# Layer 0 of a four-layer model between two scans: a third depthwise tap on TensorE, the left branch beside the scan, stores by chunk, another order on every queue

## The chip, the cores and the metric

One core of one Trainium2 chip runs the whole program. The metric is the device time of one execution in microseconds (us). Engines are named as the profile names them: PE is TensorE, DVE is VectorE, ACT is ScalarE, POOL is GpSimd, SP is SyncE, which issues the DMAs of this layer.

## What is computed

Four layers run one after the other. The change touches layer 0 alone, a block with a two-dimensional selective scan. Cut to what matters:

```python
left, right = jnp.split(x, 2, axis=-1)                 # x: 4 images, 64 x 64, 128 channels
right = _silu(_bn(_conv1x1(right, cv1_w), ...))
xh, z = jnp.split(einsum('bhwd,ed->bhwe', right, in_proj_w), 2, axis=-1)
xh = _silu(depthwise_3x3(xh, dw_w) + dw_b)             # nine taps, one weight per channel
# four directions k: row order, column order, and both reversed
x_dbl = x_proj_w[k] @ xs[k]                            # 4 rows for dt, 16 for B, 16 for C
delta = jax.nn.softplus(dt_w[k] @ dt + dt_b)
h = exp(delta * A) * h + (delta * u) * B               # along 4096 places
y = sum(h * C) + D * xs[k]
yc = layernorm(y0 + y2 + y1 + y3) * _silu(z)
xr = _silu(_bn(_conv1x1(yc @ out_proj_w, cv_w), ...))
l = _silu(bn(_conv1x1(left, cv2_w)))                   # the left branch
l = relu(bn(conv3x3(l, c1_w))); l = relu(bn(conv3x3(l, c2_w))); l = relu(_conv1x1(l, c3_w))
out = _silu(_bn(_conv1x1(concat(l, xr), cv3_w), ...)) + x
```

## The kernel before

All of layer 0 is float32 with channels on the 128 partitions. `Fori(0, NB)` runs the four images one after the other. The engines' programs are written out by hand, each in its own order, and meet only at counting semaphores: `wait_ge(name, n)` holds an engine's queue until `name` has reached `n`. An engine does its instructions strictly in the order written, so what stands behind a waiting one waits too. SP's queue of DMA issues works the same way.

One image has three parts.

**The head.** PE projects the right half of the channels (`right`, `in_xh`), ACT writes the result into the padded image `PH` (`take_xh`). The depthwise convolution goes by eight chunks `j` of 512 places: PE does the last `DWPE` taps as matmuls with diagonal weights (`depthwise(j)`, L469), DVE the other `DWV = 9 - DWPE` one by one as scalar_tensor_tensor (L1013), ACT the SiLU into `XH` (row order) and `XC` (column order) (`take_dw`, L682 and L683). POOL scales the left branch (`norm0`, L942). For the first step ACT works out the softplus in seven activations (`argument` L695 to `positive` L703), POOL adds its parts (`small` L911, `big` L916, `delta` L922) and multiplies by u (`delta_u` L927). `delta` is split in three bfloat16 parts HI, MID, LO (`high_part` L731, `middle`, `low_part`), which SP stacks in `S` (`stack`, L270, four DMAs of 64 KB each), and `delta * u` goes to DRAM and comes back as broadcasts of eight channels to 128 partitions (`load_dub`, L280, 512 KB each, a ring `DUB` of `DRING = 4`). `store_xh` (L285) and the copies of L305 put both orders of u in DRAM, `U[1]` (L303) is a copy inside SBUF.

**The scan.** 16 steps `s` (4 chunks `c` of 1024 places, 4 directions `k`), each of 16 units `n` of 8 channels by 16 states. For each unit PE spreads delta (`delta`, L396) into PSUM, ACT takes `exp_a` (L747) there, POOL makes `delta u B` (`times_b`, L931) from a broadcast, DVE scans (L1041) and multiplies by C (L1047), ACT keeps the end of the state (`keep_end`, L760), and PE sums over states (`add_y`, L426). Units 2 and 13 have their product with C on POOL (`times_c`, L935). In the same step the engines prepare the next one: ACT's seven activations, POOL's `small`, `big`, `delta` after `times_b` of units 8 and 9, then ACT's `high_part`. The 3x3 convolutions of the left branch (`conv`, L455) go partly before the scan, partly in units 13 to 15 of the first steps (`beside`, `c3`).

**The tail.** After the last step (`take_y`, L765): PE projects z (`in_z`, L591), ACT takes its SiLU (L868). The layer norm goes in two groups of four chunks: DVE adds `YA` and `YB` (L1056), PE centres (L597), ACT squares (L873), PE averages (L601), ACT takes Ln and Exp (L877, L880), DVE does two scalar_tensor_tensor (L1064, L1068). Then `xr` (L607), `take_xr` (L886), the output projection (L614, L893) and the residual (L1076). ACT holds one table set at a time: `EXP_LN` or `SILU` (`preload_act_table_set`, an ACT_TABLE_LOAD).

## Time and profile before

| | |
|---|---|
| median of 3 runs | 6773.99 us (6765.21 to 6788.72) |
| the profiled execution's own time | 6765.78 us |
| span of its trace | 6764.0 us |
| DVE busy | 5203.2 us (77%) |
| PE busy | 4847.8 us (72%) |
| POOL busy | 4108.7 us (61%) |
| ACT busy | 3587.5 us (53%) |

The span is what the trace covers from its first to its last instruction; about 2 us lie around it. The time of the profiled execution is inside the range of the runs, 8.2 us under their median. Layer 0 takes the first 4201 us of the span: the first image's scan starts at 94.4 us, the others' at 1142.3, 2189.7 and 3233.9 us. Shares are means over four layers with different limits, so what a stage is worth is read in that stage. The second image's head (from 1067 us) and the first image's tail (1012 to 1064 us) stand for the four.

### The profile page before, as it was taken

Reading aid. Unit: us, or ns where it says so; the run is one execution under the profiler, and the core shown is the slowest. Engines: PE = TensorE matmul, PEld = TensorE weight load, DVE = VectorE, ACT = ScalarE, POOL = GpSimd, SP = SyncE. Lnnn points to the kernel's source line nnn. Section 1 sums busy time; section 2 is a strip of 40 time slices with the busy share of each in tenths; the row PEclk is TensorE's granted clock in tenths of the full one; section 3 lists DMA queues with packets and bytes.
Section 4 is the critical chain, followed back from the end, with each engine's and each line's share of the span. In section 5 each row is a group of like instructions: output and inputs, shape, how many; then the busy total and the mean of one; then the engine's idle time right before and its main releaser. Section 6 shows DMA issues by size and latency. Waiting matters only on the chain. (4 is left out here: it accounts for less than half of the span.)

```text
span 6764.0 us, 67310 instructions
## 1 busy us (share of the span) xinstructions
PE 4847.8 (72%) x17476; PEld 1922.5 (28%) x17540; DVE 5203.2 (77%) x4716; ACT 3587.5 (53%) x6165; POOL 4108.7 (61%) x2187
## 2 busy tenths in 40 slices
PE   6666656666656666666566665877779889989987
PEld 2221112221112221112121111435444443344435
DVE  7999996999996999997899997454556552289952
ACT  5665656666656666665666664455541136522252
POOL 5988873888982988983798993231005530067720
PEclk8887778887878888888888787888889999999998
DMA  5777763777772777772777774000000000000006
GB/s 159 183 178 179 180 159 106 182 182 181 183 179 92 187 176 181 181 176 86 197 182 179 182 179 144 4 0 8 0 7 1 0 10 0 0 1 0 0 3 250
DMA packets 218590, 757.10 MB, mean 112 GB/s; under 512 B 32640, under 2 KB 33024, under 8 KB 211072
## 3 DMA queue, kind: packets, MB, share of 16 engines
q1 hardware_dynamic: 217984, 753.19, 43.1%
q8 instruction: 119, 1.95, 0.1%
q14 instruction: 231, 1.89, 0.1%
q10 hardware_dynamic: 256, 0.07, 0.0%
HBM read 633.46 MB, written 67.11 MB: 104 GB/s over the span
## 5 line engine op out<-in xcount | busy, mean ns | idle before, releaser
L931 POOL TENSOR_TENSOR l_R<-l_R 128x1024 f32<-128x1024 f32 x1024 | 2391.0, 2354 | 332.4 <-DMA l_R<-l_du 296.2
L1041 DVE TENSOR_TENSOR_SCAN l_PS<-l_PS,l_HL,l_R 128x1024 f32<-128x1024 f32 x896 | 2107.5, 2352 | 192.8 <-ACT l_PS L747 117.3
L396 PE MATMUL l_PS<-l_S,l_SEL 96*128 96x512 bf16 x2048 | 757.2, 459 | 1383.8 <-ACT l_HL L760 1237.3
L747 ACT ACTIVATE l_PS<-l_PS,l_A 128x512 f32<-128x512 f32 x2048 | 1266.8, 657 | 881.3 <-PE l_PS L396 881.3
L1047 DVE TENSOR_TENSOR l_R<-l_PS,l_R 128x1024 f32<-128x1024 f32 x896 | 1097.5, 1225 | 31.0
L396 PEld LDWEIGHTS l_PS<-l_S,l_SEL 96*128 96x128 bf16 x2048 | 137.9, 103 | 2173.0 <-ACT l_HL L760 1907.4
L426 PE MATMUL l_PS<-l_R,l_W 128*32 128x512 f32 x4096 | 611.8, 724 | 19.8 <-DVE l_R L1047 19.8
L367 PE MATMUL l_PS<-l_R,l_W 128*128 128x512 f32 x1024 | 582.8, 698 | 12.3 <-ACT l_MID L735 9.6
L2104 POOL TENSOR_TENSOR l3a_H<-l3a_SQ 128x512 f32<-128x512 f32 x128 | 276.2, 2158 | 459.2 <-DVE l3a_SQ L2204 459.2
L1791 POOL TENSOR_TENSOR l2f_H<-l2f_PR 128x512 f32<-128x512 f32 x128 | 161.7, 1264 | 581.4 <-DVE l2f_PR L1874 575.6
L760 ACT COPY l_HL<-l_PS 128x1 f32<-128x1 f32 x896 | 144.3, 161 | 461.6 <-DVE l_R L1047 459.6
L935 POOL TENSOR_TENSOR l_R<-l_R 128x1024 f32<-128x1024 f32 x128 | 300.6, 2349 | 99.5 <-ACT l_HL L760 99.1
L2080 ACT ACTIVATE l3a_RST<-l3a_PS 128x512 f32<-128x512 f32 x256 | 152.8, 597 | 390.8 <-PE l3a_PS L2014 380.8
L1041 DVE TENSOR_TENSOR_SCAN l_R<-l_PS,l_HL,l_R 128x1024 f32<-128x1024 f32 x128 | 299.7, 2342 | 1.0 <-ACT l_HL L760 1.0
L367 PEld LDWEIGHTS l_PS<-l_R,l_W 128*128 128x128 f32 x1024 | 233.3, 228 | 231.9 <-issue 190.3
L2021 PE MATMUL l3a_PS<-l3a_SC,l3a_W 128*128 128x512 f32 x512 | 244.7, 600 | 17.0 <-DVE l3a_SC L2198 14.7
L2014 PE MATMUL l3a_PS<-l3a_W,l3a_XS 128*128 128x512 f32 x512 | 247.8, 608 | 0.7 <-DVE l3a_RT L2138 0.7
L1747 PE MATMUL l2f_PS<-l2f_W,l2f_XN 128*128 128x512 f32 x512 | 247.1, 607 | 0.0
L1874 DVE TENSOR_TENSOR l2f_PR<-l2f_PS,l2f_GATE 128x1024 f32<-128x1024 f32 x128 | 156.7, 1224 | 116.3 <-PE l2f_PS L1747 114.7
L1301 POOL TENSOR_TENSOR l_AB<-l_T,l_SG 128x256 f32<-128x256 f32 x128 | 93.1, 727 | 249.4 <-ACT l_SG L1259 241.4
L1994 PE MATMUL l3a_PS<-l3a_XN,l3a_W 128*128 x512 | 241.0, 611 | 4.0 <-DVE l3a_XN L1122 4.0
L426 PEld LDWEIGHTS l_PS<-l_R,l_W 128*32 128x32 f32 x4096 | 121.1, 124 | 367.6 <-issue 366.4
...
## 6 DMA issues: line engine op xcount, KB each, us to landing
l_R<-l_du SPq DMA_DIRECT2D x1024, 512.0 KB, 6.4
...
```

The lines of the kernel that those rows point to most:

```text
L367: ins = nc.tensor.matmul(PS[:, out + h, :], weights, tile[:, h * CH:(h + 1) * CH], start=start, stop=stop)
L396: nc.tensor.matmul(PS[:, 2 * (n % 2) + h, :], SEL[0:96, r * P:(r + 1) * P], S[:, k % 2, q, h * CH:(h + 1) * CH], start=True, stop=True).th ...
L426: ins = nc.tensor.matmul(PS[32 * q:32 * q + 32, Y_BANK + h, :], w("sum8", 32 * r, 32), HC[n % HCRING][:, h * CH:(h + 1) * CH], start=m == ...
L747: ins = nc.scalar.activation(bank, bank, ACT.Exp, scale=A[:, k * NG + g:k * NG + g + 1])
L931: nc.gpsimd.tensor_tensor(DBU[n % BRING], DUB[n % DRING], BB[k % 2], ALU.mult).then_inc(dbu_up, 1)
L935: nc.gpsimd.tensor_tensor(HC[n % HCRING], HC[n % HCRING], CB[k % 2], ALU.mult).then_inc(hp_up, 1)
L1041: nc.vector.tensor_tensor_scan(to[:, ::turn], h[:, ::turn], DBU[n % BRING][:, ::turn], HL[:, k * NG + g:k * NG + g + 1], ALU.mult, ALU.add ...
L1047: nc.vector.tensor_tensor(HC[n % HCRING], h, CB[k % 2], ALU.mult).then_inc(hc_up, 1)
L1747: ins = nc.tensor.matmul(PS[:, (t % 2) * 2 + half, :], tile(t), w("experts", half * CH, CH), start=True, stop=True)
L2014: nc.tensor.matmul(PS[:, half, :], XS[:, t // 4 % 2, (t % 4) * P:(t % 4 + 1) * P], w("v", half * CH, CH), start=True, stop=True).then_inc( ...
L2021: ins = nc.tensor.matmul(PS[:, W_BANK[t % 2] + half, :], w("downto" if t % 2 else "upto"), V[:, t % 2, 4 * half:4 * half + 4, :].rearrange ...
L2104: nc.gpsimd.tensor_tensor(H1[:, :, :], Y[:, 0:4, :], Y[:, 4:8, :], ALU.add).then_inc(h1_up, 1)
```

## The change

- `DWPE` is 3: PE does three taps of nine, DVE six. Chunks 0 to 2 use other PSUM banks for them (`dw_bank`).
- PE and ACT start the depthwise convolution before the whole image is projected: `in_xh`, `take_xh` and `depthwise(0)` come ahead of `right(2)`. `left` comes after `depthwise(3)`.
- The first step's `small`, `big`, `delta` are DVE's, between chunks 4 and 5.
- The convolutions `c1` of the left branch leave the head. All four parts stand beside steps 0 to 3, `c2` beside steps 4 to 7 (before 2 to 5), `c3` beside 5 to 8 (before 3 to 6).
- ACT does `high_part`, `middle`, `low_part` earlier among the `take_dw`, and four of eight `begin_ya` after the first two `exp_a`.
- SP sends one broadcast ahead of the LO parts and three behind them, all four ahead of the stores of `XH` 1 to 3 and `XC`; two stores of `XC` come inside the first step. The scan waits for each chunk's store by itself (`xh_out[n]`, `xc_out[n]`).
- In the tail, the projection of z comes last, the table sets change once, PE centres the second group before the first is finished (banks 4 to 7), and DVE does its eight additions in one go.
- The SILU set is loaded once ahead of the loop over images.

```diff
-DWPE = 2
+DWPE = 3
...
+                sp.wait_ge(dw_up, b * NCH + 2)
                 store_xh(0)
-                store_xh(1)
...
                 sp.wait_ge(du_out, (s0 + 2) * 16)
-                for n in range(DRING - 1):
-                    load_dub(0, n)
+                load_dub(0, 0)
                 sp.wait_ge(lo_up, s0 + 2)
                 stack(2, LO, 0)
+                for n in range(1, DRING):
+                    load_dub(0, n)
+                sp.wait_ge(dw_up, b * NCH + 4)
+                store_xh(1)
+                sp.wait_ge(dw_up, b * NCH + 6)
+                store_xh(2)
                 sp.wait_ge(dw_up, (b + 1) * NCH)
-                store_xh(2)
+                sp.dma_start(U[1], XC[:, 0:CL]).then_inc(u_in[1], 16)
                 store_xh(3)
-                sp.dma_start(U[1], XC[:, 0:CL]).then_inc(u_in[1], 16)
-                for c in range(NC):
...
+                store_xc(0)
+                store_xc(1)
...
-                                sp.wait_ge(xc_out if k else xh_out, (b + 1) * NC * 16)
+                                sp.wait_ge((xc_out if k else xh_out)[3], (b + 1) * 16)
...
+                        if (nd < NG or not last) and not (first and n == 0):
...
+                        if first and n in (1, 2):
+                            store_xc(n + 1)
...
-                    if st < 2:
-                        ins = conv(P1, w("c1"), 2 + st, F_BANK, taps)
+                    if st < 4:
+                        pe.wait_ge(bn0_up, (b + 1) * NGR)
+                        ins = conv(P1, w("c1"), st, F_BANK, taps)
...
-                for g in (0, 1, 2):
-                    right(g)
+                right(0)
+                right(1)
                 in_xh(0)
+                depthwise(0)
+                in_xh(1)
+                depthwise(1)
+                right(2)
+                depthwise(2)
                 right(3)
-                in_xh(1)
-                depthwise(0)
+                in_xh(2)
+                in_xh(3)
+                depthwise(3)
                 left(0)
                 left(1)
-                in_xh(2)
-                depthwise(1)
+                depthwise(4)
                 left(2)
                 left(3)
-                in_xh(3)
-                depthwise(2)
                 pe.wait_ge(dw_up, b * NCH + 2)
+                pe.wait_ge(dw_acc, (b * NCH + 2) * DWV + 1)
                 halves(WDT[:, 0:P], XH[:, 0:CL]).then_inc(arg_mm, 1)
-                depthwise(3)
-                c1(0)
+                depthwise(5)
                 pe.wait_ge(xb_up, s0 + 1)
                 rows_b(0, XH[:, 0:CL])
-                depthwise(4)
-                depthwise(5)
+                depthwise(6)
                 pe.wait_ge(bb_up, s0 + 1)
                 rows_c(0, XH[:, 0:CL])
-                depthwise(6)
-                c1(1)
                 depthwise(7)
...
-                pe.wait_ge(c1_up, b * NGR + 4)
+                pe.wait_ge(l_up, (b + 1) * NGR + 2)
...
-                for g in range(NGR):
-                    for odd in range(2):
-                        pe.wait_ge(z_up, (b * NGR + g) * 2 + odd + 1)
-                        nc.tensor.matmul(PS[:, odd, :], w("in_z", odd * P, P), AB[:, 1 - odd, g * CH:(g + 1) * CH],
-                                         start=True, stop=True).then_inc(z_mm, 1)
-                pe.wait_ge(z_up, (b + 1) * NCH + 2)
...
-                for g in range(2):
...
+                centred(0)
+                meaned(0)
+                centred(1)
+                meaned(1)
+                for n in range(NCH):
+                    in_z(n)
...
-                    pe.wait_ge(ln_dve, (b + 1) * 16)
+                    pe.wait_ge(z_up, (b + 1) * NCH + 2)
+                    pe.wait_ge(ln_dve, b * 16 + 8 + 2 * g + 2)
...
-                act.wait_ge(bn0_up, (b + 1) * NGR)
+                act.wait_ge(bn0_up, b * NGR + 2)
...
+                act.wait_ge(bn0_up, (b + 1) * NGR)
                 take_c(0, s0)
+                high_part(s0)
+                take_dw(4)
                 begin_ya(0)
-                take_c1(0, 2)
-                take_dw(4)
+                middle(s0)
+                take_dw(5)
                 begin_ya(1)
-                high_part(s0)
+                low_part(s0)
+                take_dw(6)
                 begin_ya(2)
-                take_dw(5)
-                middle(s0)
                 begin_ya(3)
-                take_c1(1, 3)
-                take_dw(6)
-                low_part(s0)
-                begin_ya(4)
-                begin_ya(5)
-                begin_ya(6)
                 take_dw(7)
...
-                begin_ya(7)
                 exp_a(0, 0, b * UNITS)
                 exp_a(0, 1, b * UNITS + 1)
+                for j in range(4, NCH):
+                    begin_ya(j)
...
-                nc.scalar.preload_act_table_set(SILU)
-                act.wait_ge(x_out, (b * NGR + 1) * 16)
-                for g in range(NGR):
-                    for odd in range(2):
-                        act.wait_ge(z_mm, (b * NGR + g) * 2 + odd + 1)
-                        nc.scalar.activation(parity(Z, g, odd), rows(PS[:, odd, :]), ACT.Silu).then_inc(z_up, 1)
-                nc.scalar.preload_act_table_set(EXP_LN)
...
                 nc.scalar.preload_act_table_set(SILU)
+                act.wait_ge(x_out, (b * NGR + 1) * 16)
+                for n in range(NCH):
+                    g, odd = divmod(n, 2)
+                    act.wait_ge(z_mm, b * NCH + n + 1)
+                    nc.scalar.activation(parity(Z, g, odd), rows(PS[:, n % 4, :]), ACT.Silu).then_inc(z_up, 1)
...
                 pool.wait_ge(bn0_up, (b + 1) * NGR)
-                small(s0)
-                big(s0)
-                delta(s0)
                 delta_u(XH[:, 0:CL], s0)
...
+                    if j == 4:
+
+                        t0 = b * STEPS
+                        dve.wait_ge(tm_up, t0 + 1)
+                        nc.vector.tensor_tensor(TE, TE, TU, ALU.add).then_inc(small_up, 1)
+                        dve.wait_ge(rl_up, t0 + 1)
+                        dve.wait_ge(ln_up, t0 + 1)
+                        nc.vector.tensor_tensor(TX, TX, TL, ALU.add).then_inc(big_up, 1)
+                        dve.wait_ge(small_up, t0 + 1)
+                        dve.wait_ge(big_up, t0 + 1)
+                        dve.wait_ge(lo_up, t0 + 1)
+                        nc.vector.tensor_tensor(DL, TX, TE, ALU.add).then_inc(dl_up, 1)
...
-                        if first and n in (0, 4):
-                            dve.wait_ge(xc_out if n else xh_out, (b + 1) * NC * 16)
+                        if first and n < NC:
+                            dve.wait_ge(xh_out[n], (b + 1) * 16)
+                            dve.wait_ge(ya_up, b * NCH + 2 * n + 2)
+                        if first and NC <= n < 2 * NC:
+                            dve.wait_ge(xc_out[n - NC], (b + 1) * 16)
...
+                for j in range(NCH):
+                    yj = YA[:, j * CH:(j + 1) * CH]
+                    nc.vector.tensor_tensor(rows(yj), rows(yj), YBv[:, j * ROWS:(j + 1) * ROWS, :],
+                                            ALU.add).then_inc(ln_dve, 1)
+                for j in range(NCH):
+                    g, i = divmod(j, 4)
+                    dve.wait_ge(ln_act, b * 24 + g * 12 + 4 + 2 * i + 2)
+                    dve.wait_ge(ln_pe, b * 16 + g * 8 + 4 + i + 1)
+                    nc.vector.scalar_tensor_tensor(YA[:, j * CH:(j + 1) * CH], PS[:, j, :], w("ln_g"),
+                                                   H[:, (4 + i) * CH:(5 + i) * CH], ALU.mult,
+                                                   ALU.mult).then_inc(ln_w, 1)
+                for j in range(NCH):
+                    yj = YA[:, j * CH:(j + 1) * CH]
+                    dve.wait_ge(ln_w, b * 8 + j + 1)
+                    dve.wait_ge(z_up, b * NCH + j // 2 * 2 + 4)
+                    nc.vector.scalar_tensor_tensor(yj, yj, w("ln_b"), Z[:, j * CH:(j + 1) * CH], ALU.add,
+                                                   ALU.mult).then_inc(ln_dve, 1)
```


On SP's queue, from the first broadcasts (L280 before, L284 after) to the first load of u (L266, L270); L285/L289 are stores of `XH`, L305/L313 stores of `XC`, L303/L309 the copy to `U[1]`. Before:

```order
L280 DMA l_R<-l_du 128x1x1024 x3
L270 DMA l_S<-l_LO 32x1024 x4
L300 ISA
L285 DMA l_u<-l_R 128x1024 x2
L303 DMA l_R<-l_R 128x1024
L305 DMA l_u<-l_R 128x1024 x4
L333 ISA
L280 DMA l_R<-l_du 128x1x1024
L314 ISA
L266 DMA l_R<-l_u 128x1024
```

After:

```order
L284 DMA l_R<-l_du 128x1x1024
L274 DMA l_S<-l_LO 32x1024 x4
L284 DMA l_R<-l_du 128x1x1024 x3
L304 REGISTER_ALU
L289 DMA l_u<-l_R 128x1024
L306 REGISTER_ALU
L289 DMA l_u<-l_R 128x1024
L308 ISA
L309 DMA l_R<-l_R 128x1024
L289 DMA l_u<-l_R 128x1024
L313 DMA l_u<-l_R 128x1024 x2
```

All four broadcasts now stand ahead of every store but that of `XH` 0; before, the fourth stood behind seven copies of 512 KB.

On POOL's queue before, from `norm0` on (L910 to L922 are `small`, `big`, `delta`, L927 is `delta_u`):

```order
L950 REGISTER_ALU
L910 ISA
L911 TENSOR_TENSOR l_R<-l_R 128x1024
L916 TENSOR_TENSOR l_R<-l_R 128x1024
L922 TENSOR_TENSOR l_R<-l_R 128x1024
L925 REGISTER_ALU
L926 REGISTER_ALU
L927 TENSOR_TENSOR l_R<-l_R 128x1024
```

On DVE's queue after, between the last tap of chunk 4 and the first of chunk 5 (L1049, L1052, L1056 are the same three additions):

```order
L1039 SCALAR_TENSOR_TENSOR l_R<-l_R,l_W 128x512
L1048 ISA
L1049 TENSOR_TENSOR l_R<-l_R 128x1024
L1052 TENSOR_TENSOR l_R<-l_R 128x1024
L1056 TENSOR_TENSOR l_R<-l_R 128x1024
L1034 REGISTER_ALU
L1039 SCALAR_TENSOR_TENSOR l_R<-l_R,l_W,l_PS 128x512
```

The three additions have moved from POOL, where they stood alone, into DVE's queue, where the taps of chunks 5 to 7 stand behind them.

On ACT's queue in the tail, from the last `take_y` on (L868/L906 SiLU of z, L873/L892 squares, L877/L896 Ln, L880/L899 Exp). Before:

```order
L765 COPY l_YB<-l_PS 128x1024
L863 ACT_TABLE_LOAD
L864 REGISTER_ALU
L868 ACTIVATE l_R<-l_PS 128x8x64 x8
L869 ACT_TABLE_LOAD
L873 ACTIVATE l_R<-l_PS 128x512 x4
L877 ACTIVATE l_R<-l_PS,l_W 128x512
L879 ISA
L880 ACTIVATE l_R<-l_R 128x512
```

After, the same place, and then the end of the layer norm:

```order
L795 COPY l_YB<-l_PS 128x1024
L892 ACTIVATE l_R<-l_PS 128x512 x4
L896 ACTIVATE l_R<-l_PS,l_W 128x512
L898 ISA
L899 ACTIVATE l_R<-l_R 128x512
```

```order
L899 ACTIVATE l_R<-l_R 128x512
L901 ACT_TABLE_LOAD
L902 REGISTER_ALU
L906 ACTIVATE l_R<-l_PS 128x8x64 x8
L911 ACTIVATE l_AB<-l_PS,l_W 64x512 x4
```

Two table loads and the eight SiLU of z have left the place ahead of the squares; one load and the SiLU stand behind the norm now.

## Rows read from the trace of the kernel before

**Rows 1.** the page: DVE's products with C (count, busy us, mean ns, idle)
```profile
L1047 DVE TENSOR_TENSOR l_R<-l_PS,l_R 128x1024 f32<-128x1024 f32 x896 | 1097.5, 1225 | 31.0
```

**Rows 2.** by stretch: us; PE, PEld, DVE, ACT, POOL busy (count); PEclk, DMA, GB/s
```profile
1142.30:1205.90 63.60, 36.51 (x113) 12.33 (x115) 54.17 (x31) 32.27 (x58) 47.76 (x21) 0.74 0.81 207
1432.00:1489.00 57.00, 38.38 (x135) 11.68 (x136) 53.54 (x31) 36.72 (x64) 50.84 (x23) 0.85 0.75 182
1603.00:1660.00 57.00, 34.62 (x125) 10.35 (x126) 53.71 (x31) 34.02 (x61) 50.38 (x23) 0.80 0.74 179
```

**Rows 3.** DVE timeline, first step, second image: start, us, operation [idle before <-releaser]
```profile
1142.30 2.36 DVE L1041 TENSOR_TENSOR_SCAN l_PS<-l_PS,l_HL,l_R 128x1024 f32<-128x1024 f32 x1 [5.98 <-ACT l_PS L747]
...
1157.55 2.36 DVE L1041 TENSOR_TENSOR_SCAN l_PS<-l_PS,l_HL,l_R 128x1024 f32<-128x1024 f32 x1 [0.28 <-ACT l_HL L760]
...
1181.95 2.36 DVE L1041 TENSOR_TENSOR_SCAN l_PS<-l_PS,l_HL,l_R 128x1024 f32<-128x1024 f32 x1 [2.91 <-ACT l_HL L760]
```

**Rows 4.** timeline of ACT, tail of the first image
```profile
1020.72 1.28 ACT L869 ACT_TABLE_LOAD   x1
1022.02 0.60 ACT L873 ACTIVATE l_R<-l_PS 128x512 f32<-128x512 f32 x1
...
1025.35 0.69 ACT L877 ACTIVATE l_R<-l_PS,l_W 128x512 f32<-128x512 f32 x1 [0.26 <-PE l_PS L601]
...
1026.61 0.67 ACT L877 ACTIVATE l_R<-l_PS,l_W 128x512 f32<-128x512 f32 x1
...
1050.43 3.27 ACT L886 ACTIVATE l_AB<-l_PS,l_W 64x512 f32<-64x512 f32 x4 [2.99 <-PE l_PS L607]
```

**Rows 5.** timeline of PE, same tail
```profile
1024.30 3.60 PE L601 MATMUL l_PS<-l_R,l_W 128*128 128x512 f32 x8
1033.62 6.57 PE L597 MATMUL l_PS<-l_YA,l_W 128*128 128x512 f32 x8 [5.72 <-DVE l_YA L1056]
...
1048.41 1.98 PE L607 MATMUL l_PS<-l_YA,l_WCV 128*64 128x512 f32 x4 [4.79 <-DVE l_YA L1068]
```

**Rows 6.** timeline of DVE, same tail
```profile
1012.53 3.94 DVE L1056 TENSOR_TENSOR l_YA<-l_YA,l_YB 128x512 f32<-128x512 f32 x4 [4.88 <-ACT l_YB L765]
```

**Rows 7.** by stretch, PEclk (granted clock) third from the right
```profile
1048.40:1053.00 4.60, 4.59 (x9) 1.27 (x10) 0.00 (x0) 2.39 (x4) 0.00 (x0) 0.50 0.00 0
...
1119.00:1129.00 10.00, 6.86 (x17) 2.32 (x16) 9.61 (x14) 7.80 (x12) 0.00 (x0) 1.00 0.32 98
...
1139.00:1142.30 3.30, 1.88 (x4) 0.43 (x4) 0.00 (x0) 3.25 (x6) 1.76 (x1) 0.50 1.01 406
```

**Rows 8.** timeline of DVE, depthwise taps of the second image
```profile
1078.45 0.75 DVE L1013 SCALAR_TENSOR_TENSOR l_R<-l_R,l_W,l_PS 128x512 f32<-128x512 f32 x1 [8.23 <-PE l_PS L469]
...
1100.33 4.69 DVE L1013 SCALAR_TENSOR_TENSOR l_R<-l_R,l_W 128x512 f32<-128x512 f32 x6
...
1108.84 9.13 DVE L1013 SCALAR_TENSOR_TENSOR l_R<-l_R,l_W 128x512 f32<-128x512 f32 x6
```

**Rows 9.** timeline of ACT, same stretch
```profile
1097.76 1.11 ACT L695 ACTIVATE l_R<-l_PS,l_W 128x1024 f32<-128x1024 f32 x1 [2.44 <-PE l_PS L367]
...
1104.41 1.04 ACT L703 ACTIVATE l_R<-l_R 128x1024 f32<-128x1024 f32 x1
```

**Rows 10.** timeline of SP's DMA issues, same stretch
```profile
1128.65 1.86 SPq L280 DMA_DIRECT2D l_R<-l_du  x3
...
1144.73 1.14 SPq L280 DMA_DIRECT2D l_R<-l_du  x1
```

**Rows 11.** timeline of POOL, same stretch and first step
```profile
1133.36 7.40 POOL L931 TENSOR_TENSOR l_R<-l_R 128x1024 f32<-128x1024 f32 x3 [18.30 <-DMA l_R<-l_du]
1151.27 2.34 POOL L931 TENSOR_TENSOR l_R<-l_R 128x1024 f32<-128x1024 f32 x1 [10.51 <-DMA l_R<-l_du]
1155.07 4.66 POOL L931 TENSOR_TENSOR l_R<-l_R 128x1024 f32<-128x1024 f32 x2 [1.46 <-DMA l_R<-l_du]
...
1176.34 2.34 POOL L922 TENSOR_TENSOR l_R<-l_R 128x1024 f32<-128x1024 f32 x1 [0.43 <-issue]
```

121 lines of the change are left out of this document (59 added, 62 removed).

## The prediction

> **What bounds the kernel now.** I read the timeline of the scan first. In a step DVE has 14 scans with a product and two without, 2.36 and 1.225 us each [rows 1, 3], so it is busy 53.7 us of a later step of 57.0 [rows 2]. The change touches none of that. It can only win where DVE stands still between two images, in the first step, and in the tail. All times below are of the first image's tail and the second image's head, in us from the span's start.
>
> In the tail DVE starts its additions at 1012.53 [rows 6], and ACT comes to the last part (`take_xr`) only at 1050.43 [rows 4]. That is a chain through PE, ACT and DVE in which each waits for the others: PE stood 5.72 us before it centred the second group [rows 5].
>
> In the head the first tap starts at 1078.45 after 8.23 us of waiting, and the first scan at 1142.30 after 5.98, so DVE's taps end at 1136.3 [rows 3, 8]. In the first step the chain runs through the DMA engines and POOL: POOL stood 10.51 us before unit 3 and 1.46 before unit 4, both for a broadcast [rows 11]. From there POOL works without a break to `delta` of the next step, which ends at 1178.68; ACT's `high_part` stands in front of `exp_a` of unit 10, and DVE's scan of unit 10 starts 3.27 us after that `delta`, at 1181.95, with 2.91 of waiting [rows 3, 11]. The first step takes 63.6 us for the same DVE work [rows 2].
>
> **The tail.** New order: eight additions of 0.985 (3.94 / 4) from 1012.5 [rows 6]; PE centres behind them, the fourth ready at 1017.35; the four averages of 0.87 (3.60 for four, the last with its end [rows 5]) end at 1020.8. ACT squares meanwhile (0.60), then does four pairs of Ln and Exp, 1.26 apart [rows 4], to 1023.5. PE has centred the second group by 1024.3 since the banks are other ones. Squares to 1026.0, four pairs to 1031.0. One table load of 1.28 to 1032.3, eight SiLU of 0.60. PE has four z ready and does the next four as the banks fall free, so the eighth SiLU ends at 1037.2. Then `xr`. Before, ACT began `take_xr` 2.0 us after PE began `xr` at 1048.41 [rows 4, 5], at a granted clock of 0.50 [rows 7], which is the 1.2 GHz level; PE will now have paused only a microsecond, and after short pauses it ran at 1.00 [rows 7], so 1.1 after 1037.3, or 1038.4. Gain 12.0.
>
> The two table loads that go are worth 1.28 us each, by the row [rows 4]. The Trainium skill (ScalarE: Activation LUTs, What ACT_TABLE_LOAD costs) puts a switch of sets at about 2.66 us, with a drain behind the load. By that rule the tail would gain an estimated 1.4 us more; the trace disagrees, the next activation starts 1.30 after the load began.
>
> Bounds of the tail: PE's two first groups at the half clock cost 3.0 more each (6.57 against 3.60 [rows 5]), only part of which shows behind ACT, so 8; upwards nothing but 0.5.
>
> **The head.** PE comes to `depthwise(0)` without `right(2)`, `right(3)`, `in_xh(1)` ahead of it, but has a tap more; I estimate 2.3 us earlier, 1076.2. A chunk's taps take DVE 4.66 (0.75 and five of 0.78 [rows 8]) and no longer 5.44. Five chunks end near 1103, with a wait of 2 for `in_xh(3)`. But `left(2)` and `left(3)` now stand behind `depthwise(4)`, so the softplus chain starts late: at 1101.5, not 1097.76. It takes 7.7 to the end of L703 [rows 9], to 1109.2. So DVE waits some 5 us, and then does the three additions. DVE's product of the same length takes 1.225 [rows 1]: 1112.0. The taps of chunks 5 to 7 stand behind them: 14.0 us, and what POOL's `delta_u` costs. When POOL did its four operations beside chunk 4, six taps took 9.13 and not 4.69 [rows 8], 4.4 us for some 6 in common; one operation costs 1.9. Taps end at 1127.9.
>
> ACT: `take_b`, a table load, `take_dw(2)` and `(3)`, `take_c`, then `high_part` at 1116; PE and ACT alternate to LO at 1124.4; `take_dw(7)` ends at 1129.7; table load, `exp_a`; the first scan no longer waits for the stores of `XH` 2 and 3. First scan at 1132.4, 9.9 earlier.
>
> That isn't kept. A copy of 512 KB takes 1.3 us at the 406 GB/s of rows 7. Between POOL's starts of units 3 and 4 (1151.27, 1155.07 [rows 11]) lie one copy and one broadcast, 3.8, so a broadcast takes 2.5. The first broadcast is issued at 1122.9 (the HI and MID parts go out as soon as ACT has them; before 1128.65 [rows 10]). The second is issued behind the LO parts, at 1127.0, and is in after 4.5 us, as the first one was (1128.65 to POOL's 1133.36 [rows 10, 11]): 1131.5. Units 0 to 3 are served in time. But ahead of the fifth broadcast stand the third and fourth and seven copies (three of `XH`, two of `XC`, `U[1]`, the load of u): 1131.5 + 2 x 2.5 + 7 x 1.3 + 2.5 = 1148.1, and half a microsecond for the gaps. POOL takes 2.34: scan of unit 4 at 1151.0, against 1157.55 [rows 3]. The sixth is another copy and broadcast behind, 1152.4. From there POOL has nine operations of 2.34 and a gap of 0.43 to the end of `delta`: 1173.8 against 1178.68. The scan of unit 10 follows 3.27 later, at 1177.1. What is kept is 4.9. Bounds: 10 if the transfers keep up (the whole gain of the first scan), 2 if SP, which waits for `XH` 3's store before it issues the load of u and the fifth broadcast, leaves the DMA engines idle for 3 us.
>
> **The moved convolutions.** `c1` in steps 0 and 1 replaces other parts of `c1`; steps 6 and 7 get a convolution they did not have. A step with one took 57.0, a later step without one 57.0 [rows 2]. Nothing, or 0.3 a step (2 us in all). What hides it is DVE's 53.7 us; without that cover PE's six matmuls of 0.87 a step would be 5.2.
>
> **Sum.** 12.0 + 4.9 = 16.9 an image, four images 68, less 2: 66. From 6765.8, the profiled execution's time, to 6700. The median of the runs lies 8 us above that execution, so I forecast a median of 6708.
>
> **Rivals.**
> - The start is kept whole. If a broadcast beside copies costs less than my 2.5, units 4 to 6 aren't late: 22 an image, 88, 6686. For it: later steps carry 16 broadcasts without much waiting. Against it: the two bounds above fitted the arrival before.
> - Both halves pay little: PE works at 1.2 GHz in the tail (8 an image), and 2 or 3 of the start are kept: 42 to 44, 6731. For it: PE went to half clock after pauses of 4.79 and 5.72 [rows 5, 7]. The Trainium skill (TensorE: Matmul & The Clock Gate, HAM oscillation) warns of pauses between bursts that bring the clock down; the rows with 0.50 agree.
> - No measurable change: the head gains nothing and the tail below 5 an image, 6755 or more. That needs the clock and another wait in the tail, behind which nothing points.
> - Slower: DVE's queue. The three additions stand ahead of chunks 5 to 7. Each microsecond that ACT's chain is late beyond 1109.2 delays the taps, `take_dw(7)` and the first scan alike, once the 4.9 are used up. To lose more than the tail gains, the chain must end at least 17 us later, at 1126. It would need ACT to be held before `argument`, which waits for PE's `left(3)`. At 20 us late the time is 6786.
>
> **Chances.** Forecast 0.52 (6696 to 6720), start kept whole 0.17, both small 0.21, no change 0.07, slower 0.03. About 0.3% (20 us) is what a measurement of this kernel can tell from no change; the first three cases lie beyond it: faster 0.90, same 0.07, slower 0.03. The range 6680 to 6740 takes in the three first cases.
>
> **What would show it.** In the profile after: `take_xr` 26 us after DVE's first addition of the tail (before 37.9); one table load in the tail; first tap 2 us earlier; DVE waiting some 5 us ahead of its three additions; the first scan 56 us after the first tap (before 63.9); a wait of about 4 us at the scan of unit 4, for POOL and behind it a DMA, and 3 at unit 10; steps 6 and 7 as long as before. I am wrong if the first step shows no wait at unit 4, if PE's clock is at 0.5 through the tail, or if steps grow.

## The result and the profile after

| | before | after |
|---|---|---|
| median | 6776.34 us (6765.21 to 6788.72, 4 runs) | 6701.97 us (6698.88 to 6705.06, 4 runs) |
| the profiled execution's span | 6764.0 | 6703.3 |
| of it layer 0 | 4201.5 | 4131.6 |
| layers 1 to 3 (the same code) | 2562.5 | 2571.7 |

The ratio of after to before is 0.989, with a 95% interval of 0.9872 to 0.9908, so 74 us faster where 66 were forecast. Layer 0 itself is 69.9 us shorter in the trace. Layers 1 to 3, which nothing touched, differ by 9.2 us between the two profiled executions; over all profiles below they took 2556 to 2573. That is why the end of layer 0 (the end of the last residual addition, L1115) stands beside the medians from here on. It is the end in one execution, and it has a spread of its own: the 60 steps behind the first ones took 3380 to 3392 us in all in every kernel below but the one with doubled convolutions.

The 69.9 us by stage, each worked out from the timelines of both kernels for the four images:

| stage | before, mean of the images | after, mean | in all |
|---|---|---|---|
| tail (last scan to end of the residual) | 59.90 | 48.54 | -45.4 |
| the three loop boundaries, to PE's first `right` | 2.3 | 1.6 | -2.1 |
| head (PE's first `right` to first scan) | 75.05 | 65.10 | -39.8 |
| first step | 61.92 | 65.32 | +13.6 |
| the other 60 steps together | | | +3.6 |
| the program's start, to PE's first `right` | 19.3 | 19.5 | +0.2 |

The tail first. DVE's timeline has the eight additions in one piece; ACT's has one table load and the SiLU of z behind the norm (start, us, operation, count, idle and releaser), image 0:

```profile
1006.17 7.69 DVE L1095 TENSOR_TENSOR l_YA<-l_YA,l_YB 128x512 f32<-128x512 f32 x8 [4.88 <-ACT l_YB L795]
```

```profile
1026.80 1.28 ACT L901 ACT_TABLE_LOAD   x1
1028.09 3.27 ACT L906 ACTIVATE l_R<-l_PS 128x512 f32<-128x512 f32 x6
...
1034.26 3.15 ACT L911 ACTIVATE l_AB<-l_PS,l_W 64x512 f32<-64x512 f32 x4 [1.18 <-PE l_PS L636]
```

`take_xr` (L911) follows the first addition by 28.1 us, where [rows 4, 6] had 37.9. In the images 1, 2 and 3 it is 25.4, 26.9 and 25.4. What differs between them is how long PE's first centring group takes: 6.58, 3.93, 5.39 and 3.92 us. These are PE's rows of image 0 and of image 1:

```profile
1007.35 6.58 PE L604 MATMUL l_PS<-l_YA,l_W 128*128 128x512 f32 x8 [2.29 <-DVE l_YA L1095]
...
2038.92 3.93 PE L604 MATMUL l_PS<-l_YA,l_W 128*128 128x512 f32 x8 [2.28 <-DVE l_YA L1095]
```

The granted clock in each of these two tails, while PE sums the last unit and then in the centring group (us; PE, PEld, DVE, ACT, POOL busy; then PEclk, DMA share, GB/s):

```profile
1001.42:1005.06 3.64, 3.64 (x16) 0.60 (x16) 0.00 (x0) 0.06 (x1) 0.00 (x0) 0.50 0.00 0
1007.35:1013.93 6.58, 6.58 (x9) 2.85 (x10) 6.51 (x7) 1.79 (x3) 0.00 (x0) 0.56 0.76 306
...
2033.00:2036.64 3.64, 3.64 (x16) 0.61 (x16) 0.00 (x0) 0.07 (x1) 0.00 (x0) 0.50 0.00 0
2038.92:2042.85 3.93, 3.93 (x9) 1.51 (x10) 3.93 (x5) 1.79 (x3) 0.00 (x0) 1.00 0.94 371
```

So PE was at 0.50, the 1.2 GHz level, before the pause already, in both tails: it had stood for 5.0 us ahead of these 3.64 us of sums. After the same pause (2.29 and 2.28 us) the group ran at 1.00, the 2.4 GHz level, in image 1, and for most of its time still at 0.50 in image 0.

The head, image 1 (the second). PE starts at 1049.49. DVE's taps and additions:

```profile
1058.83 0.75 DVE L1039 SCALAR_TENSOR_TENSOR l_R<-l_R,l_W,l_PS 128x512 f32<-128x512 f32 x1 [5.49 <-PE l_PS L484]
1059.61 3.90 DVE L1039 SCALAR_TENSOR_TENSOR l_R<-l_R,l_W 128x512 f32<-128x512 f32 x5
...
1091.01 1.23 DVE L1049 TENSOR_TENSOR l_R<-l_R 128x1024 f32<-128x1024 f32 x1 [3.32 <-ACT l_R L749]
...
1093.46 1.23 DVE L1056 TENSOR_TENSOR l_R<-l_R 128x1024 f32<-128x1024 f32 x1
```

A chunk's taps are 4.66 long and no longer 5.44 [rows 8], and DVE waits ahead of its additions for ACT's chain, whose `argument` starts at 1084.24. The scans of the first step, with the waits that remain:

```profile
1114.57 2.36 DVE L1082 TENSOR_TENSOR_SCAN l_PS<-l_PS,l_HL,l_R 128x1024 f32<-128x1024 f32 x1 [4.39 <-ACT l_PS L777]
1119.90 2.36 DVE L1082 TENSOR_TENSOR_SCAN l_PS<-l_PS,l_HL,l_R 128x1024 f32<-128x1024 f32 x1 [1.71 <-DMA l_u<-l_R]
...
1127.65 2.36 DVE L1082 TENSOR_TENSOR_SCAN l_PS<-l_PS,l_HL,l_R 128x1024 f32<-128x1024 f32 x1 [1.88 <-ACT l_PS L777]
...
1134.09 2.36 DVE L1082 TENSOR_TENSOR_SCAN l_PS<-l_PS,l_HL,l_R 128x1024 f32<-128x1024 f32 x1 [2.83 <-POOL l_R L956]
...
1158.98 2.36 DVE L1082 TENSOR_TENSOR_SCAN l_PS<-l_PS,l_HL,l_R 128x1024 f32<-128x1024 f32 x1 [3.05 <-ACT l_HL L790]
```

The scan of unit 4 comes 19.52 us after the first one, where [rows 3] had 15.25. Behind it stands POOL, and behind POOL the fifth broadcast. POOL's row of unit 4, and SP's queue ahead of it:

```profile
1131.62 2.35 POOL L956 TENSOR_TENSOR l_R<-l_R 128x1024 f32<-128x1024 f32 x1 [10.34 <-DMA l_R<-l_du]
```

```profile
1105.35 0.57 SPq L284 DMA_DIRECT2D l_R<-l_du  x1
1106.76 2.41 SPq L274 DMA_DIRECT2D l_S<-l_LO  x4
1109.22 1.87 SPq L284 DMA_DIRECT2D l_R<-l_du  x3
1111.22 1.00 SPq L289 DMA_DIRECT2D l_u<-l_R  x2
1112.37 0.53 SPq L309 DMA_DIRECT2D l_R<-l_R  x1
1112.94 0.63 SPq L289 DMA_DIRECT2D l_u<-l_R  x1
1113.61 1.06 SPq L313 DMA_DIRECT2D l_u<-l_R  x2
1123.38 0.32 SPq L270 DMA_DIRECT2D l_R<-l_u  x1
1123.83 0.54 SPq L284 DMA_DIRECT2D l_R<-l_du  x1
```

Between 1114.67 and 1123.38 SP issues nothing. It stands at the load of u (L270), which waits for the last store of `XH`, with the fifth broadcast behind it. But the DMA engines have work all that time: the copies issued ahead of it. Their share (second from the right) is full while SP stands, and dips only behind it:

```profile
1114.67:1123.38 8.71, 2.29 (x4) 0.87 (x5) 6.93 (x4) 4.70 (x9) 6.60 (x3) 0.50 1.02 349
1126.00:1128.00 2.00, 0.37 (x2) 0.00 (x0) 0.35 (x1) 1.81 (x3) 0.00 (x0) 1.00 0.80 145
```

The trace also has the times from issue to landing. The fourth broadcast was in at 1118.5 (8.0 us after its issue), the last of the six copies behind it at 1126.0 (11.9), and the fifth broadcast, with the load of u ahead of it, at 1131.5 (7.6). POOL starts unit 4 at 1131.62.

By stretch, the first step and the step of index 6, which now has a convolution:

```profile
1114.57:1180.28 65.71, 37.22 (x115) 12.09 (x117) 54.21 (x30) 35.82 (x64) 51.93 (x23) 0.76 0.82 228
...
1463.37:1520.67 57.30, 39.02 (x140) 12.55 (x140) 53.90 (x31) 36.65 (x64) 51.30 (x23) 0.88 0.72 178
```

### The profile page after: what moved, and what is told of

It is laid out like the page before. It is cut to its first block and busy times, and to the rows that moved or that the text cites. A ratio compares the mean times of both kernels' runs of the same rounds, so it can differ in the third digit from the quotient of the medians.

```text
span 6703.3 us, 67518 instructions
## 1 busy us (share of the span) xinstructions
PE 4849.4 (72%) x17540; PEld 1926.7 (29%) x17604; DVE 5176.1 (77%) x4696; ACT 3569.8 (53%) x6154; POOL 4078.9 (61%) x2175
## 5 line engine op out<-in xcount | busy, mean ns | idle before, releaser
L409 PE MATMUL l_PS<-l_S,l_SEL 96*128 96x512 bf16 x2048 | 750.0, 455 | 1342.4 <-ACT l_HL L790 1218.7
L409 PEld LDWEIGHTS l_PS<-l_S,l_SEL 96*128 96x128 bf16 x2048 | 137.7, 103 | 2137.1 <-ACT l_HL L790 1866.3
L2060 PE MATMUL l3a_PS<-l3a_SC,l3a_W 128*128 128x512 f32 x512 | 244.7, 600 | 22.1 <-DVE l3a_SC L2237 20.2
```

The source lines that it names most:

```text
L409: nc.tensor.matmul(PS[:, 2 * (n % 2) + h, :], SEL[0:96, r * P:(r + 1) * P], S[:, k % 2, q, h * CH:(h + 1) * CH], start=True, stop=True).th ...
L2060: ins = nc.tensor.matmul(PS[:, W_BANK[t % 2] + half, :], w("downto" if t % 2 else "upto"), V[:, t % 2, 4 * half:4 * half + 4, :].rearrange ...
```

## The experiments

Apart from `after`, the runs belong to four groups, each timed with the kernel before beside it. The median of before was 6763.21 in the first group (e1 to e4), 6774.09 in the second (after_again, e9, e5, e10), 6775.1 in the third (e11, e6, e13b) and 6771.65 for e12. Medians are compared inside a group, ratios across groups. "Layer 0" is its end in the profiled execution. The last two columns are for image 1: from DVE's first tap to SP's first broadcast, and to the second step's first scan. The other images differ from image 1 by up to 3.2 us in the last column, in e12 by up to 4.7.

| kernel | median | ratio, 95% interval | layer 0 | to broadcast | to step 2 |
|---|---|---|---|---|---|
| before | | 1 | 4201.5 | 50.2 | 127.4 |
| after | 6701.97 | 0.989 [0.9872, 0.9908] | 4131.6 | 46.5 | 121.5 |
| e1_tail_only | 6720.62 | 0.9934 [0.9917, 0.995] | 4167.9 | | |
| e2_head_only | 6734.33 | 0.9956 [0.9939, 0.9972] | 4176.3 | | |
| e3_adds_on_pool | 6694.85 | 0.9903 [0.9887, 0.992] | 4129.6 | 47.6 | 122.0 |
| e4_two_taps | 6669.27 | 0.9861 [0.9845, 0.9877] | 4103.6 | 43.2 | 117.9 |
| after_again | 6703.12 | 0.9892 [0.9875, 0.9908] | 4130.2 | 46.5 | 121.1 |
| e9_argument_first | 6687.63 | 0.9871 [0.9855, 0.9888] | 4111.7 | 43.9 | 118.4 |
| e5_queue_order | 6684.01 | 0.9869 [0.9852, 0.9885] | 4109.0 | 46.5 | 115.9 |
| e10_two_then_three | 6674.83 | 0.9854 [0.9837, 0.987] | 4107.9 | 43.1 | 117.5 |
| e11_both_orders | 6648.35 | 0.9815 [0.9799, 0.9832] | 4090.6 | 43.1 | 111.9 |
| e6_pe_kept_busy | 6694.67 | 0.9887 [0.987, 0.9903] | 4121.5 | | |
| e13b_convs_twice | 6777.45 | 1.0012 [1.0002, 1.0022] | 4200.5 | | |
| e12_all | 6647.55 | 0.9819 [0.9805, 0.9832] | 4081.0 | 45.3 | 114.4 |

**The two halves apart.** The kernel before with the hunks of the tail only (order of centring and means, banks, `in_z` behind the norm, eight additions in one go, the table loads):

```diff
+                centred(0)
+                meaned(0)
+                centred(1)
+                meaned(1)
+                for n in range(NCH):
+                    in_z(n)
```

> The kernel before with nothing but the new order of the tail (PE, ACT, DVE; the projection of z last, one table load less). My theory: the tail is worth 10 to 12.5 us an image, as in the trace of the change (41.7 us from the first addition to the last residual in the first image, 52.0 before), and it adds to the head's share without touching it: 40 to 50 us in all, 6726 to 6736 if the kernel before is 6776, layer 0 ending near 4157 instead of 4201. The heads and the first steps keep their old lengths (75 us from PE's start to the first scan, 61 to 64 us the first step). Rival: the table loads and the head share a gain (the next head starts on a warm PE), then this alone gives less than 35.

And all of the change but these hunks:

> The changed kernel with the old tail (z first, two table switches). My theory: the head brings 10 us to the first scan and gives 3.5 of it back in the first step, so 6 to 7 us an image, 24 to 28 in all: 6748 to 6752 if the kernel before is 6776, layer 0 ending near 4175. Together with the tail alone this must make up the change's 70 to 74 us. Rival: the head's 10 us an image are kept whole, 40 us, and the tail is worth less than 35.

(The hunks of the tail take out two table loads of an image, not one.) Measured: 42.6 and 28.9 us faster than before, 71.5 together, against 71.0 for the whole change beside its own before (after_again). By the medians the halves add up, each within some 11 us. The ends of layer 0 don't show it: 33.5 and 25.2 us earlier, 58.7 together, against 69.9 and 71.3 for the whole. Most of what is missing lies in the heads of the first kernel. Its tails are 49.1 us long on average (48.5 in the change), but its three heads behind a tail took 77.7 and not 75.0 (all four heads together are 8.5 us longer), where the expectation had them unchanged. Whether the new tail lengthens the old head or this execution, the slowest of the kernel's four, was an odd one is open.

**The three additions.** The change with `small`, `big` and `delta` given back to POOL:

```diff
                 pool.wait_ge(bn0_up, (b + 1) * NGR)
+                small(s0)
+                big(s0)
+                delta(s0)
                 delta_u(XH[:, 0:CL], s0)
```

> The changed kernel with the first step's three additions back on POOL. On DVE they took 3.6 us after a wait of 3.3; on POOL they take 2.6 each beside the taps, which slow down by about 4 us, but DVE no longer stands still. My theory: delta comes 3.5 to 4 us later (7.9 instead of 3.7 after L733), LO and the first broadcast with it up to 3 us, taps end about where they do now; the first scan 0 to 3 us later, and since the first broadcast gates the whole transfer chain the loss of up to 3 stays: 0 to 12 us slower than the change, 6702 to 6714. Rival (DVE's queue is what costs): taking the additions out of it brings the taps' end forward by 3 us or more and the kernel is faster than 6700.

Measured: a ratio of 0.9903 against 0.989 (the median of 6694.85 stands beside a before that was 13 us lower than the one that the expectation reckoned with). The intervals overlap, and layer 0 ended 2 us earlier. From the first tap on, the first broadcast went out 1.1 us later in image 1 and 1.4 later on the mean of the four, the second step began 0.5 and 2.5 later. So the additions on POOL cost some 2.5 us an image up to there, inside the expected range, and the 60 other steps, 9 us shorter in this execution, hide it in layer 0. The first scan came no earlier either (56.1 after the first tap, 55.7 in the change), which speaks against the rival that DVE's queue costs.

**The third tap.** The change with two taps on PE for all chunks:

```diff
-DWPE = 3
+DWPE = 2
```

> The changed kernel with two taps on PE and seven on DVE (DWPE 2). DVE has 8 x 0.78 = 6.2 us more in a head; three chunks of them (2.3 us) stand behind the additions on the way to the first scan, the other five eat the wait of 3.3 ahead of them and push the additions by 0.6. My theory: first scan 2.3 to 3 us later (65 to 68 us after PE's start), but unit 4 waits for its broadcast anyway, whose chain starts from delta: only some 0.6 to 1 us an image is lost at the end of the first step, 6703 to 6706. Rival: the taps are the path to the first scan and the third tap on PE carries the head's gain, 3 us an image, 6712 or more.

This missed on the other side: 94 us faster than before, and some 20 faster than the change by the ratios (0.9861 against 0.989, of 6763). In its trace `argument` starts 30.44 us after PE's first `right`, not 34.75. PE has five matmuls of 0.86 less ahead of it. DVE's additions no longer wait, and the first broadcast goes out 3.3 us earlier after the first tap. The rows of `argument`, of the first addition, and of the first and the fifth broadcast:

```profile
1068.19 1.11 ACT L725 ACTIVATE l_R<-l_PS,l_W 128x1024 f32<-128x1024 f32 x1
```

```profile
1075.43 1.22 DVE L1049 TENSOR_TENSOR l_R<-l_R 128x1024 f32<-128x1024 f32 x1
```

```profile
1089.38 0.57 SPq L284 DMA_DIRECT2D l_R<-l_du  x1
...
1107.57 1.01 SPq L284 DMA_DIRECT2D l_R<-l_du  x1
```

DVE has eight taps of 0.78 more, and its first scan comes 67.7 us after PE's first `right`, 2.6 later than in the change. But the first step is 58.7 long and not 65.7. So the first scan is not the end that counts. Two theories were then put to the test together: A, that the third tap makes the argument late, and B, that SP's order of the transfers costs.

> The changed kernel itself, timed beside the other kernels of this group. Both theories expect the ratio to the kernel before that it had, 0.987 to 0.991, and its first steps of the four images at 65 us. The two theories of why the first step is longer than with two taps on TensorE. Theory A: the third tap of chunks 0 to 4 stands on PE's queue ahead of the argument of the softplus, which starts 4.35 us later by it, and everything that the scan needs from the DMA queue starts as much later. Theory B: the softplus chain is early enough, and what costs is the order in which SP issues the transfers (three stores of XH, two of XC, U[1] and the load of u ahead of the fifth broadcast).

**The argument earlier, three taps kept.**

```diff
                 depthwise(3)
                 left(0)
                 left(1)
-                depthwise(4)
                 left(2)
                 left(3)
...
                 halves(WDT[:, 0:P], XH[:, 0:CL]).then_inc(arg_mm, 1)
+                depthwise(4)
                 depthwise(5)
```

> The changed kernel with PE's depthwise of chunk 4 moved from before the last two left groups to behind the argument, still with three taps. By theory A the argument starts 2.7 us earlier (three matmuls of 0.86 and a wait), DVE's wait ahead of its three additions falls from 3.3 us to under 1, and the kernel is 2 to 3 us an image faster than the changed one, 8 to 12 in all. By theory B nothing comes of it: 0 to 3 us in all.

Measured: 15.5 us faster than after_again, more than theory A's 8 to 12, and layer 0 is 18.5 shorter. Of these, 10.6 lie between the first taps and the second steps of the four images, inside theory A's range; the tails give 1.6 and the 60 other steps 5.3, where nothing was edited. DVE's wait ahead of the additions is gone (it waits 2.38 for chunk 4's matmuls instead), and everything behind is 2.7 earlier from the first tap on:

```profile
1080.03 0.75 DVE L1039 SCALAR_TENSOR_TENSOR l_R<-l_R,l_W,l_PS 128x512 f32<-128x512 f32 x1 [2.38 <-PE l_PS L484]
1080.81 4.30 DVE L1039 SCALAR_TENSOR_TENSOR l_R<-l_R,l_W 128x512 f32<-128x512 f32 x5
1085.03 1.22 DVE L1049 TENSOR_TENSOR l_R<-l_R 128x1024 f32<-128x1024 f32 x1
```

**SP's order.**

```diff
                 store_xh(0)
+                sp.wait_ge(dw_up, b * NCH + 4)
+                store_xh(1)
...
                 load_dub(0, 0)
+                sp.wait_ge(dw_up, b * NCH + 6)
+                store_xh(2)
                 sp.wait_ge(lo_up, s0 + 2)
                 stack(2, LO, 0)
-                for n in range(1, DRING):
-                    load_dub(0, n)
+                load_dub(0, 1)
+                load_dub(0, 2)
...
                 sp.dma_start(U[1], XC[:, 0:CL]).then_inc(u_in[1], 16)
+                load_dub(0, 3)
                 store_xh(3)
...
-                store_xc(0)
-                store_xc(1)
...
-                        if n == 1 and not (c == NC - 1 and k >= 2):
+                        if n == (6 if first else 1) and not (c == NC - 1 and k >= 2):
...
-                        if first and n in (1, 2):
-                            store_xc(n + 1)
+                        if first and 1 <= n <= NC:
+                            store_xc(n - 1)
```

> The changed kernel with another order on SP's queue: the second store of XH right behind the first, the third behind the first broadcast, U[1] ahead of the fourth broadcast, the fifth broadcast ahead of the stores of XC, these one by one at units 1 to 4, and the first load of u at unit 6. By theory B the wait of the scan at unit 4 (2.8 us) goes and the first step is 4 us shorter in each image, 12 to 18 us in all. By theory A the broadcasts still begin as late, and what was ahead of the fifth one is only moved: 0 to 6 us.

Measured: 19.1 us faster than after_again, as theory B had it. The first steps are 59.7, 59.5, 59.9 and 61.1 long. The fifth broadcast goes out at 1105.52, ahead of the first scan, and POOL's waits are short. SP's rows and then POOL's of units 1 to 4:

```profile
1103.63 0.60 SPq L284 DMA_DIRECT2D l_R<-l_du  x1
1104.27 1.12 SPq L289 DMA_DIRECT2D l_u<-l_R  x1
1105.52 0.92 SPq L284 DMA_DIRECT2D l_R<-l_du  x1
```

```profile
1106.64 4.76 POOL L954 TENSOR_TENSOR l_R<-l_R 128x1024 f32<-128x1024 f32 x2 [2.41 <-DMA l_R<-l_du]
1112.80 2.35 POOL L954 TENSOR_TENSOR l_R<-l_R 128x1024 f32<-128x1024 f32 x1 [1.39 <-DMA l_R<-l_du]
1116.04 2.35 POOL L954 TENSOR_TENSOR l_R<-l_R 128x1024 f32<-128x1024 f32 x1 [0.89 <-DMA l_R<-l_du]
```

It landed 65.8 us after the first tap (72.6 in the change). So both theories hold, of two costs that stand one behind the other.

**Two taps ahead of the argument, three behind it.** DVE's taps per chunk become a list, and the counts of `dw_acc` follow it:

```diff
-        DWV = 9 - DWPE
+        DWV = [7] * 5 + [9 - DWPE] * 3
+        ACCS = sum(DWV)
```

> The changed kernel with two taps on PE for chunks 0 to 4, which stand ahead of the argument, and three for chunks 5 to 7, which stand behind it. By theory A it keeps the 20 us that two taps for all chunks gained over the changed kernel, and DVE has three taps of 0.78 less ahead of the first scan: 20 to 29 us faster than the changed kernel, unless the last broadcasts set the start then. By a rival, that the third tap is bad wherever it stands since PE's matmuls of the later chunks delay B's and C's rows, it is 5 to 15 us faster, less than with two taps for all.

Measured: 28.3 us faster than after_again, at the upper end of theory A's range. The table's last column tells against the reason given there, though. The first scan comes 52.8 us after the first tap, 6.4 earlier than with two taps for all, and the second step starts at the same time, 117.5 against 117.9 (117.7 against 118.3 on the mean of the four images). Three taps fewer on DVE bought 0.7 us an image at most. With SP's order of the change the second step comes 74.4 to 74.9 us after the first broadcast in image 1 of all six of after, after_again, e3, e4, e9 and e10, and 73.9 to 76.9 in all their images. In image 1 the first scan comes 8.5 to 9.8 us after that broadcast in five of them and 16.0 in e4, whose second step is no later for it. With the other order the second step comes 68.8 us after the first broadcast in the next kernel and 69.3 in e5 (68.3 to 70.8 over their images).

**Both.** The kernel of two then three taps, with SP's other order:

> Two taps on PE for chunks 0 to 4 and three for chunks 5 to 7, and SP's other order, in one kernel. If the late argument and the order of the transfers are two costs that stand one behind the other, the gains add up: the two-then-three kernel gained 28 us over the changed one and the other order 19, so 44 to 50, a ratio to the kernel before of 0.982 to 0.983, with first steps of 60 us and gaps between last and first scan of 112. If both only shift the same wait (the arrival of the fifth broadcast), the second brings nothing on top of the first: 0.985.

Measured: a ratio of 0.9815, 54.8 us under after_again's 6703.12 where the two edits alone had 47 together. In layer 0 it is 39.6 us, where they had 43.5 together. So they add up, as far as these measurements tell, with first steps of 58.6 to 59.8 and gaps between last and first scan of 111.0 to 113.0. The second step starts 9.5 us earlier from the first tap on than in the change: 3.4 for the earlier broadcast, 6.1 for the order.

**PE's clock in the tail.** The change with a matmul whose result nobody reads, in PE's pause:

```diff
                 add_y(3, NDIR - 1, NC - 1, s0 + STEPS - 1)
+                nc.tensor.matmul(PS[:, 7, :], w("center"), AB[:, 1, 0:CH], start=True, stop=True)
```

> The changed kernel with one more matmul (128x512 into the free bank 7, result unused) between the last sum of the scan and PE's pause of 2.3 us ahead of the tail. If the pause alone decides PE's clock in the tail, the first centring group takes 3.6 to 3.9 us in all four images and not 6.6 and 5.4 in two of them, 4 us in all. If the clock depends on what ran longer before it, one matmul more changes nothing or makes each tail 0.8 later.

Measured: the first centring group takes 3.90 to 3.92 us in all four images, after pauses of 0.29 to 1.23. In the 40 tails of the ten profiles with this tail and without the matmul it took 3.9 twelve times, 5.4 eighteen times and 6.3 to 6.6 ten times, after 2.27 to 2.29 each time. In e12, which has the matmul too, it is 3.9 in all four again. Here it is in image 0 of e6:

```profile
1005.98 3.91 PE L605 MATMUL l_PS<-l_YA,l_W 128*128 128x512 f32 x8 [1.23 <-DVE l_YA L1096]
```

The tails of e6 add up to 190.0 us, those of the ten others to 192.5 to 197.0, 195.0 on average: 5 us in all, where 4 were expected. Layer 0 ends 8.7 us before after_again's; in the ratio (0.9887 against 0.9892) it is 3 us and inside the intervals. That a matmul here gives the tail its full clock is shown in eight tails of eight; its worth in the whole time is a few microseconds. Whether it does so by the shorter pause or by the added work is not told apart, since PE was at 0.50 to 0.59 in all these tails through the sums ahead of the pause.

**The cover of the convolutions.** Each matmul of `c1` and `c2` twice (which doubles their sums, so that the kernel's result is another):

```diff
-                        ins = nc.tensor.matmul(PS[:, bank, :], weights[:, t * P:(t + 1) * P],
-                                               src[:, g * ROW8 + t // 3:g * ROW8 + t // 3 + ROW8, t % 3:t % 3 + IMG],
-                                               start=(t == 0), stop=(t == 5))
+                        for twice in range(2):
+                            ins = nc.tensor.matmul(PS[:, bank, :], weights[:, t * P:(t + 1) * P],
+                                                   src[:, g * ROW8 + t // 3:g * ROW8 + t // 3 + ROW8, t % 3:t % 3 + IMG],
+                                                   start=(t == 0 and twice == 0), stop=(t == 5 and twice == 1))
```

> The changed kernel with each matmul of the left branch's convolutions c1 and c2 done twice, so 12 and not 6 of 0.87 us in each of steps 0 to 7 of an image (the values of c1 and c2 are doubled, else all is computed). If DVE's 53.7 us of a step cover PE's work, as the prediction has it, steps 0 to 7 stay at 57 us and the time within 10 us of the changed kernel's. If PE is close to its limit there, part of the 5.2 us a step shows: 2 us a step would be 64 us in all.

Measured: 0.0120 of the ratio above after_again, 81 us, and 70 in layer 0, 2.2 for each of 32 steps. DVE's 53.7 us of a step are no cover for whatever PE is given. The matmuls stand in units 13 to 15, PE's queue does the spreading of delta (L409) between them, and ACT and then DVE wait for that. What DVE waited for in 353 us of steps with convolutions of image 1 (engine, tile and line <- releaser; us in total, times, longest), in this kernel:

```profile
DVE l_R L1083 <- ACT l_HL L791: 11.4, 6, 2.3
DVE l_PS L1083 <- ACT l_PS L778: 10.6, 21, 1.5
DVE l_PS L1083 <- ACT l_HL L791: 2.4, 6, 0.7
DVE l_PS L1083 <- POOL l_R L957: 1.2, 4, 0.3
```

and in 340 us of the changed kernel:

```profile
DVE l_PS L1082 <- ACT l_PS L777: 11.4, 19, 1.3
DVE l_PS L1082 <- POOL l_R L956: 1.7, 4, 0.8
DVE l_PS L1082 <- ACT l_HL L790: 1.2, 3, 0.6
```

These are 25.6 and 14.3 us over some six steps, 1.9 a step. One convolution a step fits, two do not.

**All four edits.** Both orders, `depthwise(4)` behind the argument, and the extra matmul:

> The four edits together on the changed kernel: two taps on PE for chunks 0 to 4 and three for 5 to 7, depthwise of chunk 4 behind the argument, SP's other order, and the extra matmul ahead of the tail. Beyond the kernel with both orders (ratio 0.9815) the moved depthwise takes two matmuls of 0.86 off the argument's queue, 1.7 us an image or 7 in all, and the extra matmul some 4 in all: 8 to 14 us, a ratio of 0.9794 to 0.9803. If DVE's taps and not the argument set the first scan by now, only the 4 us of the extra matmul are left: 0.981.

Measured: 6647.55, a ratio of 0.9819, the same as e11's 0.9815 within the intervals; the 8 to 14 us are not there in the time. Layer 0 ended 9.5 us earlier in the profile. Of these the tails gave 7.2, as all four had the full clock. From PE's first `right` to the second step it took 120.2 us on average and 120.4 in e11, so the moved `depthwise(4)` brought nothing of its expected 1.7 us an image.

The argument does start 1.8 us earlier after the first tap. But PE's last `depthwise(7)` now waits 2.82 us, in each of the four images, for DVE's first tap of chunk 5, which stands behind the additions, and `middle` is behind it on PE. The first broadcast goes out 42.1 to 42.2 us after the first tap in three images, only 0.9 earlier than in e11 (43.1), and 45.3 in image 1, where PE's clock fell as well. PE's row, and ACT's that waits, in image 1:

```profile
1078.24 5.49 PE L483 MATMUL l_PS<-l_R,l_W 128*128 128x512 f32 x6 [2.82 <-DVE l_R L1039]
```

```profile
1086.33 1.01 ACT L765 CAST l_MID<-l_PS 128x1024 bf16<-128x1024 f32 x1 [4.37 <-PE l_PS L379]
```

and PE's row at the same place of image 2:

```profile
2095.94 2.84 PE L483 MATMUL l_PS<-l_R,l_W 128*128 128x512 f32 x6 [2.82 <-DVE l_R L1039]
```

A matmul of float32 has two records; the six of `depthwise(7)` take 5.49 in image 1 and 2.84 in the three others. By stretch, with the granted clock third from the right, in images 1 and 2:

```profile
1078.24:1083.70 5.46, 5.46 (x7) 2.36 (x8) 5.32 (x6) 3.72 (x5) 1.81 (x1) 0.50 0.49 167
2095.94:2098.78 2.84, 2.84 (x7) 1.40 (x8) 2.81 (x2) 2.84 (x4) 1.81 (x1) 1.00 0.47 190
```

Ahead of the pause PE was at 1.00 in both (1073.00 to 1075.42, and 2090.00 to 2093.12). So the edit that brought 15 us alone met another queue here, and over the same pause of 2.82 us PE fell to the half clock in one image of four. Of the kernels tried, e11 and e12 are the fastest, 54 us or 0.8% under the change.

## Why the prediction came out right, and where it was off

- **The number.** A median of 6708 was forecast and 6701.97 measured. Some of this nearness is luck. The sum gave 6700 for a profiled execution, and the one profiled took 6705.06: layer 0 was 69.9 us shorter, 66 by the forecast, and layers 1 to 3 were 9.2 longer, which nothing explains. The prediction then put the median 8 us above the profiled execution; it lay 3 below. Inside layer 0 the tail gave 0.6 us an image less than forecast and the start 1.6 more.
- **The tail** (12.0 an image): 11.4. `take_xr` was forecast 25.9 us behind the first addition; two images had 25.4, one 26.9 and one 28.1. The two late ones are the bound that the prediction named, PE's first group at the half clock for a part or nearly all of its time. The two table loads gone were 1.28 each. The prediction's estimate of 1.4 us more for a drain counts one load where two went; the trace shows no such drain, as the first SiLU starts 1.29 after the load began (1026.80 to 1028.09).
- **First tap** 2.3 earlier: 2.0 (9.34 us after PE's first `right`, before 11.36).
- **Softplus chain** at 25.3 us after the first tap: 25.4. **DVE's wait** ahead of the additions, some 5: 3.32. The term was too big since the taps of chunks 3 and 4 beside `norm0` took 5.1 and 5.4 and not 3.9, so that DVE came later to the same point. (The wait of 2.42 for chunk 3 was in the sum, as 2.)
- **First scan** 9.9 earlier: 9.9 as the mean of the four images (39.8 / 4), and 55.7 us after the first tap, forecast 56.2.
- **What is kept** of it, 4.9: 6.5 an image (39.8 less the first steps' 13.6, over four). The arrival of the fifth broadcast was right: the scan of unit 4 was forecast 74.8 us after the first tap and came at 75.3, that of unit 10 at 100.9 and came at 100.2. Up to unit 10 the mean of the four images is 5.8 earlier from PE's first `right`. Behind it the step took 21.4 us on average and before 22.1, which is the other 0.8; most of it is image 1 of before, with 23.9 where its other images had 21.4 to 21.7. Two waits on the way were not foreseen, 1.71 at unit 1 for the store of `XH` 1 and 1.88 at unit 3, where ACT waited for PE and PE 2.66 for `U[1]`. They cost nothing of their own at unit 4: POOL's product there hangs on the fifth broadcast alone, so DVE would have waited so much longer.
- **Why not all is kept**: the prediction named two reasons, the seven copies ahead of the fifth broadcast and, as a bound, SP that stands at the load of u. The trace tells them apart. SP stands for 8.7 us, but the DMA engines are full meanwhile (1.02), with the six copies behind the fourth broadcast, which land 1.25 us apart (1118.5 to 1126.0). The load of u and the fifth broadcast then took 5.4 us more. By the prediction's 1.3 and 2.5 they need 3.8, so SP's stand cost an estimated 1.6 us at most and the copies the rest. The forecast had 17.1 us from the arrival of the second broadcast to that of the fifth (1131.5 to 1148.6), and it was 17.3 (1114.2 to 1131.5). The bound, engines idle for 3 us, did not come about. e5 took both away at once and won 5.3 us an image in layer 0.
- **The convolutions**, nothing: the steps of index 6 and 7 took 57.0 and 57.0 before and 56.8 and 57.7 after, as means of the four images. But the reason given, DVE's 53.7 us as a cover, was too generous. Twice the matmuls cost 2.2 us a step and not nothing.
- **What the prediction didn't see**: it gave the third tap a price of its own only on DVE, as 0.78 less a chunk. On PE's queue the same tap stands five times ahead of the argument. By e4 it costs 3.0 us an image net from the first tap to the second step (means of 121.3 in after_again and 118.3; 3.7 from PE's first `right`), and e9, which moves the three matmuls of chunk 4 behind the argument, wins 2.7 there. It was inside the sum (the chain at 1101.5 was worked out with it) and so did no harm to the number, yet the part of the change that was read as a gain is a loss.
- **A sum that doesn't close**: 14 scans with a product and two without come to 54.9 us by the two durations, not 53.7. The records overlap a little, so DVE's 53.7 is the reading of [rows 2] and not their sum.
